# Factor and sum fused behind two graph convolutions, their biases added two passes earlier

## The diff under test

Behind conv2 and conv3 a half was taken into x by three operations: product times `dis` into `y`, `y` plus bias, x plus `y`. Now one operation for each block of 128 nodes does x = product * `dis` + x, with `dis` as a scalar of the partition; the moments follow as before. The biases of the two convolutions are added to all of x in one VectorE operation (128 x 6272) in an earlier edge phase: that of conv2 in the edge phase ahead of conv1, that of conv3 in the edge phase ahead of conv3.

```diff
--- before.py
+++ after.py
@@ -244,7 +244,7 @@
     return LONE_TURN.index(n) if n in LONE_TURN else None
-def aggregate_phase(nc, env, table, scale, clear, flags=None):
+def aggregate_phase(nc, env, table, scale, clear, flags=None, bias=None):
@@ -482,6 +482,9 @@
             if clear:
                 nc.vector.memset(env.acc[:, 0:NWIN], 0.0)
             nc.vector.memset(ready_mark[:, :], 0.0).then_inc(added, BANKS * GT)
+            if bias is not None:
+                row = env.rows[:, env.row_names.index(bias), :].unsqueeze(1).to_broadcast([P, NB, F])
+                nc.vector.tensor_tensor(env.X[:, :, :], env.X[:, :, :], row, ALU.add)
             if flags == "make":
                 make_flags()
             scale_rows(0, 0, 0)
@@ -1358,7 +1361,6 @@
         both = range(len(HALVES))
         take = kind != "start"
         weight = {"conv1": env.L0W1, "conv2": env.L0W2, "conv3": env.L2W}.get(kind)
-        bias = {"conv1": 0, "conv2": 1, "conv3": 2}.get(kind)
         factor = {"start": 0, "conv1": 0, "conv2": 0, "attend": 1, "conv3": 1}.get(kind)
         normed = kind not in ("conv1", "hop")
         refill = kind in ("start", "conv1", "attend")
@@ -1526,7 +1528,7 @@
                         nc.scalar.copy(env.acc[:, bass.ds(it * BW + a, z - a)], flip[:, a:z]).then_inc(refilled[half], 1)
             turns(act, NTURNS, body)
-        steps = 2 * {"start": 3, "conv1": 1, "conv2": 6, "attend": 4, "conv3": 10, "hop": 0, "last": 6}[kind]
+        steps = 2 * {"start": 3, "conv1": 1, "conv2": 4, "attend": 4, "conv3": 8, "hop": 0, "last": 6}[kind]
         @block.vector
         def _(dve):
@@ -1580,15 +1582,18 @@
                             link(ins)
                         elif kind == "attend":
                             link(V.tensor_tensor(x_half, x_half, prod_rows, ALU.add))
+                        elif kind in ("conv2", "conv3"):
+                            for b in range(a, z):
+                                ins = V.scalar_tensor_tensor(
+                                    out=x_block(it, b), in0=prod[:, b * P:(b + 1) * P],
+                                    scalar=env.dis[:, bass.ds(it * BG + b, 1), factor:factor + 1].rearrange("p a o -> p (a o)"),
+                                    in1=x_block(it, b), op0=ALU.mult, op1=ALU.add)
+                            link(ins)
                         else:
                             link(V.tensor_tensor(y_half, prod_rows, dis(a, n), ALU.mult))
                         dve.sem_inc(product_taken[half], 1)
                         if kind == "conv1":
                             V.tensor_tensor(y_half, y_half, row("L0_gnn_b1", n), ALU.add).then_inc(y_ready[half], 1)
-                        elif bias is not None:
-                            link(V.tensor_tensor(y_half, y_half, row(env.row_names[bias], n), ALU.add))
-                        if kind in ("conv2", "conv3"):
-                            link(V.tensor_tensor(x_half, x_half, y_half, ALU.add))
                     if kind in ("start", "conv2", "attend", "conv3"):
                         norm.take_moments(half, lambda b: x_block(it, b), link)
                     elif kind == "last":
@@ -2035,7 +2040,7 @@
         degrees_phase(nc, env)
         node_phase(nc, env, "start")
-        aggregate_phase(nc, env, env.Htab, "edge", False)
+        aggregate_phase(nc, env, env.Htab, "edge", False, None, "L0_gnn_b2")
         node_phase(nc, env, "conv1")
         aggregate_phase(nc, env, env.Htab, "edge", False, "make")
         node_phase(nc, env, "conv2")
@@ -2045,7 +2050,7 @@
         attend_phase(nc, env, keys, env.kidx_groups, env.Qtab, 1, F, -1e9, 1e-10, 1.0)
         node_phase(nc, env, "attend")
-        aggregate_phase(nc, env, env.Htab, None, False)
+        aggregate_phase(nc, env, env.Htab, None, False, None, "L2_gnn_bias")
         node_phase(nc, env, "conv3")
         project_phase(nc, env, "diffusion")
```

## What the kernel has to compute

```python
def gcn_conv(x, W, b, src, dst, ew, n_nodes):
    h = x @ W
    deg = segment_sum(ew, dst, n_nodes) + 1.0
    dis = where(deg > 0, rsqrt(deg), 0.0)
    agg = segment_sum(h[src] * (dis[src] * ew * dis[dst])[:, None], dst, n_nodes)
    return agg + h * (dis * dis)[:, None] + b

h = maximum(layernorm(x), 0)
x = x + gcn_conv(relu(gcn_conv(h, W1, b1)), W2, b2)      # "conv1", "conv2"
h = maximum(layernorm(x), 0)
x = x + attention(h)                                     # "attend"
h = maximum(layernorm(x), 0)
x = x + gcn_conv_with_weights_of_one(h, weight.T, bias)  # "conv3"
h = maximum(layernorm(x), 0)
x = x + diffusion(h)                                     # four "hop" passes, "last", feed forward
```

## Where the time went without the edit

| | |
|---|---|
| time, median of three | 10658.97 us |
| the profiled execution's own time | 10680.17 us |
| its span | 10678.3 us |
| busy over the span: GpSimd, VectorE, TensorE, ScalarE | 68%, 54%, 49%, 18% |
| stretch from 2370 to 2432 us (node phase conv2), 62 us: VectorE, TensorE, ScalarE, GpSimd busy | 45.46, 22.91, 17.77, 6.86 us |
| stretch from 4895 to 5005 us (node phase conv3), 110 us: the same | 74.70, 24.46, 35.52, 7.97 us |
| one turn of conv2 on VectorE (product taken at 2379.93 and at 2390.22 us) | 10.29 us |
| one turn of conv3 on VectorE (reciprocal at 4924.97 and at 4942.58 us) | 17.61 us |
| edge phase ahead of conv3: VectorE idle from 3882.04 us on, until its first sum at 3891.42 us | 9.38 us |

### Its profile

One profiled execution on the slowest core, in us unless ns is written; L12 is line 12 of the kernel. 1 busy time (PEld: TensorE's weight loads), 2 busy tenths in 40 slices (PEclk: granted clock), 3 DMA queues, 4 the chain that ended last, 5 costly groups with the idle time before them and its releaser, 6 DMA issues. The chain is left out here.

```text
span 10678.3 us, 207377 instructions
## 1 busy us (share of the span) xinstructions
PE 5223.9 (49%) x24370; PEld 4411.2 (41%) x24370; DVE 5739.2 (54%) x17435; ACT 1930.9 (18%) x5120; POOL 7210.1 (68%) x7605
## 2 busy tenths in 40 slices
PE   1344434448777744443677744443444444444445
PEld 1333333334566633332566643333333333333333
DVE  6444554454677743334688864444444444444444
ACT  4000000003677720002566620000000000000002
POOL 7777677760677747772577747776777677767771
PEclk9999955558677755555777765555555555555556
DMA  1222212214666622111666632222222222122211
GB/s 38 57 56 56 57 54 56 56 57 180 185 177 177 177 57 56 56 56 45 163 176 177 176 97 56 56 56 59 56 56 56 59 56 56 56 59 56 56 56 37
DMA packets 819105, 889.11 MB, mean 83 GB/s; under 512 B 297386, under 2 KB 665304, under 8 KB 811450
## 3 DMA queue, kind: packets, MB, share of 16 engines
q0 software_dynamic: 259968, 590.81, 19.7%
q1 hardware_dynamic: 531324, 279.49, 9.3%
q10 hardware_dynamic: 26432, 6.82, 0.3%
HBM read 779.49 MB, written 117.36 MB: 84 GB/s over the span
## 5 line engine op out<-in xcount | busy, mean ns | idle before, releaser
L411 PE MATMUL sums<-onehot,rows 128*128 128x128 f32 x11256 | 2921.3, 440 | 4147.3 <-DVE rows L427 3237.3
L411 PEld LDWEIGHTS sums<-onehot,rows 128*128 128x128 f32 x11256 | 2510.5, 328 | 4558.7 <-DVE rows L427 2065.8
L387 POOL DMA_INDIRECT rows<-Ftab,idx x3216 | 3054.4, 950 | 1024.2 <-issue 951.4
L387 POOL DMA_INDIRECT rows<-Htab,idx x2412 | 2296.3, 952 | 832.4 <-issue 678.1
L506 DVE TENSOR_TENSOR acc<-acc,sums 128x128 f32 x5824 | 1669.6, 287 | 1178.9 <-PE sums L411 559.4
L427 DVE TENSOR_TENSOR rows<-rows,W 128x512 f32<-128x512 f32 x832 | 567.4, 682 | 1712.0 <-DMA rows<-Ftab,idx 1666.5
L654 POOL DMA_INDIRECT big<-Ktab,idx x832 | 792.1, 952 | 557.0 <-DMA idx<-kidx_groups 304.3
L654 POOL DMA_INDIRECT big<-FTtab,idx x832 | 820.5, 986 | 426.7 <-issue 229.7
L84 DVE TENSOR_TENSOR onehot<-iota_near,dloc 128x512 f32<-128x512 f32 x1456 | 994.2, 683 | 0.3
L427 DVE TENSOR_TENSOR rows<-rows,eweight 128x512 f32<-128x512 f32 (+1 forms) x416 | 283.3, 681 | 869.1 <-DMA rows<-Htab,idx 846.4
L690 PE MATMUL want<-win,spread 128*128 128x128 f32 (+1 forms) x3328 | 659.9, 358 | 146.7 <-ACT spread L780 111.6
(11 more groups left out here) (262 smaller groups left out, 5369.7 us busy)
## 6 DMA issues: line engine op xcount, KB each, us to landing
lone<-Ftab ACTq DMA_DIRECT2D x7552, 0.5 KB
lone<-Ftab SPq DMA_DIRECT2D x6784, 0.5 KB
lone<-Htab ACTq DMA_DIRECT2D x5664, 0.5 KB
lone<-Htab SPq DMA_DIRECT2D x5088, 0.5 KB
win<-Dtab SPq DMA_DIRECT2D x832, 68.0 KB
win<-Qtab SPq DMA_DIRECT2D x832, 64.0 KB
rows<-Ftab,idx POOLq DMA_INDIRECT x3216
Ktab<-kv SPq DMA_DIRECT2D x49, 1024.0 KB
```

The source lines that it names most:

```text
L387: nc.gpsimd.indirect_dma_start(rows[:, k, u, :], None, table, bass.IndirectOffsetOnAxis(ap=idx[:, n % 2, k, u:u + 1], axis=0)).then_inc(fe ...
L411: ins = nc.tensor.matmul(sums[:, k % BANKS, u, :], lhsT=lhsT, rhs=onehot[:, k, u, :], start=True, stop=True)
```

## Forecast, written ahead of the run

VectorE was taken to bound the node phases: 70.4 us removed over 14 turns, about 2.2 to 2.4 us a turn added, 38 us saved; bias passes cost 0 to 2 us. Forecast 10622 us, range 10612 to 10634.

## On the chip

About level: a run takes 0.21% less time than it did.

The changed kernel takes 10637.03 us (median of 12 runs, 10628.76 to 10642.62) where the kernel before takes 10659.19 us (12 runs). The ratio is 0.9979, with a 95% interval of 0.9971 to 0.9987: 22.2 us faster, 0.21%. The forecast was 10622 us with a range up to 10634.

What follows compares the result with a forecast made beforehand.

Steps and rivals of the forecast that it cites:

- VectorE sets the pace of the node phases: Node phases of conv2 and conv3: VectorE turns take 10.29 and 17.61 us; other engines finish well inside a turn.
- The price of the small operations: Node phases: seven added 128-column operations a turn, 0.25 to 0.3 us each, about 2.2 to 2.4 us a turn.
- The bias passes should hide: Two edge phases: passes of about 6.5 us fit VectorE idles of 7.34 and 9.38 us, costing 0 to 2 us.
- The argument that the gathers run four groups ahead: Edge phases with bias passes: gathers running four groups ahead take up a small overhang of a pass.
- The strongest way to the other side: Node and edge phases: 98 small operations at 0.75 us cost 73.5 us, passes delay gathers 13 us, giving 10675 us.

## Afterwards

### Why the prediction was right in its direction and missed its range

**The main cause of the outcome.** The forecast was 10622 us, in a range of 10612 to 10634. 10637.03 us was measured, 22.2 us less than the 10659.19 us before (ratio 0.9979, 0.9971 to 0.9987). Fusing the three operations into one a block shortened the two node phases by 32 to 34 us; the two bias passes over x, put at the start of two edge phases, held up GpSimd's first gather there by 5.6 us each and took 11 us back by the traces. The sum is 21 to 23 us. With the passes left out the kernel took 10625.32 us, inside the range and 30.4 us less than the kernel before beside it.

**VectorE sets the pace of the node phases: right.** The take-in of conv2 (from the first read of the product to the first moment) went from 5.03 us a turn to 2.49 us, and the turn with it, from 10.29 to 7.99 us; a turn of conv3 went from 17.61 to 15.30 us. No other engine took its place as the limit.

**The price of the small operations: a little low.** No operation of that size was in the profile, and 0.25 to 0.3 us each with a gap of 0.15 us before the moments was expected. They cost 0.28 us each (four in 1.13 us), inside the estimate, but the gap was 0.24 us, and the idle ahead of each half grew by 0.11 us. These terms give 2.05 to 2.4 us a turn, where the forecast went on with 2.2 to 2.4; 2.49 us was measured. A saving of 38 us was expected; the traces show 32 to 34, and the timed runs of the kernel without the passes 30.4, with an interval of 19 to 44 us.

**The bias passes should hide: this step failed, and it put the time outside the range.** It was argued that VectorE waits over 7 us at that place for gathered rows anyway and that a pass takes about 6.5 us, with at most 2 us of cost for both. Both durations held (the pass took 6.69 us). The cost was 11 us by the traces, some 10 of the 15 us by which the saving fell short; by the medians it was 7 to 8 us, and then the dearer fused operations are about as large a part. What was not asked is what the pass does to the engine that VectorE waits for. The first gather took 6.75 us instead of 1.17 in one phase and 6.49 instead of 0.97 in the other, ended about 1 us after the pass, and the second gather came 5.6 us late each time. The argument that the gathers run four groups ahead was turned the wrong way round: being ahead covers a late VectorE, and here the gathers themselves were late. They are the pace of the phase, so inside it nothing was made good: from first to last gather the phases took 1009.7 and 1008.2 us with the passes in an otherwise unchanged kernel, and 1003.8 and 1003.0 us in the changed kernel without them.

**What about the pass blocks the gather.** Not its length, its place or its writes, but its second input in SBUF. With the bias row copied to PSUM, so that the pass reads x from SBUF and the row from PSUM, the pass took 6.68 us, the gathers beside it 1.17 and 0.95 us, and the kernel 10623.12 us (ratio 0.9969 to before, 0.9957 to 0.9981). In the kernel before, a clear of 5.39 us that reads nothing left gathers at 0.95 us, and three comparisons with two SBUF inputs stretched one to 4.03 us. The Trainium skill says so on the page "SBUF — State Buffer", section "Who interferes with whom": a VectorE instruction with two SBUF inputs contends with a GpSimd instruction that reads SBUF. The section "Summary: rules for kernel authors" of the same page adds that the second to issue blocks until the first finishes. For the passes the traces agree: the pass started 0.98 us ahead of the gather (284.33 and 285.31 us), which ended 1.04 us after it. Beside the three comparisons the order isn't so plain: the gather's record starts 0.17 us ahead of the first, and it was the gather that was stretched.

**The strongest way to the other side did not come.** It was a time of 10675 us, from small operations of 0.75 us and 13 us of passes (its sum left out the gaps before the moments, 4.2 us at 0.15 us each); the operations cost 0.28 us, but the second half, 13 us for passes that don't hide, was close to the 11 us found.

**What stays open.** The cost of the passes is 11 us by the traces and 7 to 8 us by the medians (7.4 us with the passes alone, 8.2 us between the savings with and without them), with intervals that hold either. The stage of gathers behind conv3, which no run changes, was 3 to 8 us shorter in the two traces with late starts than in the three others; whether that is the difference isn't shown. What made the idle ahead of each half 0.11 us longer was not tried.

### What to carry to other kernels

An idle stretch of one engine is free only if the work put there doesn't slow the engine that it waits for. Before moving a VectorE pass beside GpSimd gathers, count its SBUF inputs: with two, the pass here ran on GpSimd's time; with one of the two in PSUM it held up no gather. A single SBUF input is no guarantee for every operation: beside two TENSOR_SCALAR operations with one each, a gather took 2.82 us. Look in the trace for a gather already stretched beside such an operation; here one of 4.03 us, beside comparisons with two SBUF inputs, stood in the profile of the kernel before.

### What the runs showed of the hardware

- A long VectorE addition with both inputs in SBUF held up a gather issued by GpSimd behind it until it had ended: 6.75 and 6.49 us for one gather beside 6.69 us of VectorE, 1.17 and 0.97 us beside a pass of 6.68 us with one input in PSUM.
- Two TENSOR_SCALAR operations of 1.56 and 1.54 us, each with one input in SBUF, stretched a gather to 2.82 us; a clear of 5.39 us stretched none (0.95 us each).
- The location of the second input made no difference to the pass itself: 6.69 us from SBUF, 6.68 us from PSUM.
- Fusing into smaller pieces paid even with more operations: seven of 128 columns with their scalar took 2.49 us a turn to the moments, six of 512 and 384 columns 5.03 us. Four in a row took 1.13 us.
